# A message-passing layer on one core: three more side pairs, eight chunk columns loaded row by row by SyncE, and a new order on VectorE and ScalarE

**Trace summary.** How to read it: one execution, slowest core, us unless ns; L and a number is a source line. 1 busy time by engine, 2 the same in 40 slices (tenths; PEclk the granted TensorE clock), 3 DMA queues, 4 the chain that set the end, 5 groups by cost and what they waited for, 6 DMA issues and landing times.

```text
span 922.8 us, 21040 instructions
## 1 busy us (share of the span) xinstructions
PE 831.8 (90%) x7362; PEld 739.7 (80%) x7362; DVE 601.5 (65%) x2489; ACT 223.7 (24%) x505; POOL 683.8 (74%) x726
## 2 busy tenths in 40 slices
PE   1499999999999999999998999999999999989984
PEld 1388889888888888988887887777888877878873
DVE  6956666767766666776665666665665666666642
ACT  1313222222221222222221222122222121222221
POOL 7777777777777777777777777777777777777771
PEclk9799999999999999999999999999999999999995
DMA  9233434333333333333333333333333333333210
GB/s 230 70 92 94 96 77 99 94 79 97 94 79 97 96 87 87 96 81 94 94 78 79 96 83 91 95 79 80 95 93 79 96 79 91 82 96 79 55 41 19
DMA packets 79388, 81.23 MB, mean 88 GB/s; under 512 B 55166, under 2 KB 55166, under 8 KB 79280
## 3 DMA queue, kind: packets, MB, share of 16 engines
q0 software_dynamic: 22976, 35.30, 17.9%
q1 hardware_dynamic: 42288, 39.22, 15.2%
q10 hardware_dynamic: 14016, 5.32, 2.4%
HBM read 77.37 MB, written 2.40 MB: 86 GB/s over the span
## 4 chain that ended last, share of the span: by engine, by line
POOL 46%; PE 31%; issue 16%; DVE 4%; DMA 1%; DVEq 1%; ACT 0%; POOLq 0%; ACTq 0%
POOL x_src L302 46%; PE side_ps L755 15%; PE ep L733 7%; PE win_ps L765 5%; PE tp L720 2%; DVE left L460 1%; DVE left L456 1%; DMA x_rows<-in_x 1%; PE win_ps L741 1%; PE node_ps L774 0%; DVE pieces L458 0%; DVEq L606 0%; DVE pieces L462 0%; PE node_ps L781 0%; DVE pieces L454 0%
## 5 line engine op out<-in xcount | busy, mean ns | idle before, releaser
L302 POOL DMA_INDIRECT x_src<-in_x,src_idx x718 | 683.1, 951 | 219.9 <-issue 217.6
L755 PE MATMUL side_ps<-pieces,hots 128*128 128x288 bf16 (+1 forms) x3136 | 417.0, 286 | 0.0
L755 PEld LDWEIGHTS side_ps<-pieces,hots 128*128 128x128 bf16 (+1 forms) x3136 | 307.2, 98 | 71.0 <-DVE hots L512 0.2
L512 DVE TENSOR_SCALAR hots<-side_off 128x256 bf16<-128x256 int16 (+1 forms) x1568 | 254.4, 249 | 1.1
L534 DVE TENSOR_TENSOR msg<-ep,x_src 128x384 f32<-128x384 f32 x196 | 103.1, 551 | 149.5 <-DMA x_src<-in_x,src_idx 116.4
L733 PE MATMUL ep<-w_edge_t,attr_t 97*128 97x96 f32 x1564 | 189.2, 274 | 4.6 <-ACT attr_t L343 4.6
L733 PEld LDWEIGHTS ep<-w_edge_t,attr_t 97*128 97x128 f32 x1564 | 184.5, 193 | 7.5 <-ACT attr_t L343 5.1
L343 ACT ACTIVATE attr_t<-tp 96x512 f32<-96x512 f32 x196 | 104.4, 581 | 322.7 <-PE tp L720 322.7
L765 PE MATMUL win_ps<-onehot,msg 128*96 128x96 f32 x1564 | 151.7, 251 | 26.1 <-DVE side_off L501 23.3
L765 PEld LDWEIGHTS win_ps<-onehot,msg 128*96 128x96 f32 x1564 | 145.7, 167 | 32.5 <-issue 27.5
L720 PE MATMUL tp<-ident,attr 128*96 128x128 f32 (+1 forms) x782 | 102.3, 274 | 4.0 <-issue 4.0
(11 more groups left out here) (59 smaller groups left out, 202.8 us busy)
## 6 DMA issues: line engine op xcount, KB each, us to landing
attr<-in_edge_attr SPq DMA_DIRECT2D x97, 384.0 KB
x_src<-in_x,src_idx POOLq DMA_INDIRECT x718, 2.5
x_rows<-in_x ACTq DMA_DIRECT2D x4, 576.0 KB, 9.2
out<-y ACTq DMA_DIRECT2D x48, 48.0 KB
src_idx<-in_src SPq DMA_DIRECT2D x97, 4.0 KB
dst_idx<-in_dst SPq DMA_DIRECT2D x97, 4.0 KB
dst_rows<-in_dst ACTq DMA_DIRECT2D x1, 384.0 KB, 6.8
attr<-in_edge_attr SPq DMA_DIRECT2D x1, 252.0 KB
```

The source lines that it names most:

```text
L302: nc.gpsimd.indirect_dma_start(out=x_src[0:pc, s, k, :], out_offset=None, in_=x, in_offset=bass.IndirectOffsetOnAxis(ap=src_idx[s][0:pc, k ...
L512: nc.vector.tensor_scalar(hots[0:at, b, :, :], side_off[i % 2][0:at, :, :], float(P * b), None, ALU.is_equal).then_inc(hot_made, 1)
L755: last = nc.tensor.matmul(side_ps[:, c, 0:PIECES * F], hots[0:at, b, c, :], pieces[0:at, b, :, :], start=(b == 0), stop=(b == XT))
```

**Old kernel.**

| what | value |
|---|---|
| time, median of 3 runs | 926.24 us (925.53 to 927.28) |
| the profiled execution's own time | 924.65 us |
| its span | 922.8 us |
| TensorE matmul busy | 831.8 us (90%) |
| VectorE busy | 601.5 us (65%) |
| ScalarE busy | 223.7 us (24%) |
| GpSimd busy | 683.8 us (74%) |
| mean DMA rate | 88 GB/s |

**Computes.**

```python
x, src, dst, edge_attr  # x: 6250 x 96 f32; 100,000 edges, dst sorted ascending
ea = edge_attr @ W_edge.T + b_edge
msg = relu(x[src] + ea)                                  # 100,000 x 96
aggr = segment_sum(msg, dst, num_segments=6250)
h = (1.0 + eps) * x + aggr
h = relu(h @ W1.T + b1) @ W2.T + b2
out = layernorm(x + h)                                   # no scale, no shift, eps 1e-5
```

**Change tried.** The number of pairs goes from 32 to 35. In eight further chunks GpSimd leaves out the last column; SyncE loads that column's sources as one row, reads them into registers, and loads the 128 rows of x one by one, twelve for each chunk of its loop; VectorE adds that column in an operation of its own. On VectorE the copy of a pair's sources (take_side) moves one chunk earlier, to behind the hots, and add_chunk moves from ahead of the second group of hots to behind the wait for the window sum. On ScalarE root moves behind the two copies. The store of the last tile is split: ScalarE stores 96 rows of it, SyncE the last 10.

```diff
--- before.py
+++ after.py
@@ -17,8 +17,10 @@
 W = 96
 SLOTS = 6
 TAKEN = 2
-PAIRS = 32
+PAIRS = 35
 PIECES = 3
+ROW_TILES = 8
+ROWS_EACH = 12
 BATCH = 7
 LN_EPS = 1e-5
 
@@ -68,13 +70,25 @@
         for n in range(parts):
             (after_project if n % 2 else after_turn)[begin + n // 2] = (i, cut[n], cut[n + 1])
 
+
+    rowed = []
+    for q in range(ROW_TILES):
+        c = SLOTS + -(-P * (q + 1) // ROWS_EACH) - 2
+        while c in pair_of:
+            c += 1
+        rowed.append(c)
+    row_tile_of = {t: q for q, t in enumerate(rowed)}
+    assert len(row_tile_of) == ROW_TILES and max(rowed) < LAST
+
     def shape_of(t):
 
         return (PL, KL) if t == LAST else (P, K)
 
     def pooled(t):
 
-        return KL if t == LAST else (K - TAKEN if t in pair_of else K)
+        if t == LAST:
+            return KL
+        return K - TAKEN if t in pair_of else (K - 1 if t in row_tile_of else K)
 
     def uses(t):
 
@@ -101,6 +115,9 @@
     def tile_rows(j):
 
         return P if j < XT else XREST
+
+
+    SPREAD = XREST - XREST % 16
 
     def summed_by(j):
 
@@ -120,6 +137,8 @@
         dst_idx = [sb(f"dst_idx{s}", [P, K], I32) for s in range(SLOTS)]
         attr = [sb(f"attr{s}", [P, K, F]) for s in range(SLOTS)]
         x_src = sb("x_src", [P, SLOTS, K, F])
+        row_src = [sb(f"row_src{m}", [1, P], I32) for m in range(2)]
+        x_row = [sb(f"x_row{m}", [P, F]) for m in range(2)]
         side_f = sb("side_f", [P, TAKEN])
         side_off = [sb(f"side_off{m}", [P, TAKEN, P], I16) for m in range(2)]
         hots = sb("hots", [P, TILES, TAKEN, P], BF16)
@@ -187,11 +206,15 @@
         attr_loaded = [sem(f"attr_loaded{s}") for s in range(SLOTS)]
         gathered = [sem(f"gathered{s}") for s in range(SLOTS)]
         last_gathered = sem("last_gathered")
+        row_src_loaded = [sem(f"row_src_loaded{m}") for m in range(2)]
+        row_loaded = [sem(f"row_loaded{m}") for m in range(2)]
         rows_loaded = [sem(f"rows_loaded{j}") for j in range(3)]
         weight_loaded = [sem(f"weight_loaded{j}") for j in range(3)]
         bias_loaded = [sem(f"bias_loaded{j}") for j in range(3)]
         x_loaded = [sem(f"x_loaded{j}") for j in range(PARTS + 1)]
         eps_loaded = sem("eps_loaded")
+        end_stored = sem("end_stored")
+        sp_steps = sem("sp_steps")
         stored = [sem(f"stored{m}") for m in range(2)]
 
         iotas_made = sem("iotas_made")
@@ -218,6 +241,7 @@
         copied = sem("copied")
         projected = sem("projected")
         added = sem("added")
+        row_added = sem("row_added")
         relued = sem("relued")
         dst_taken = sem("dst_taken")
         rel_made = sem("rel_made")
@@ -265,6 +289,33 @@
                              edge_attr[bass.ds(t * CHUNK, pc * kc), :].rearrange("(p k) f -> p k f", k=kc)
                              ).then_inc(attr_loaded[s], 16)
 
+            def load_row_src(q):
+
+                first = rowed[q] * CHUNK + K - 1
+                with nc.allow_non_contiguous_dma(reason="a column of a chunk's sources as one row"):
+                    sp.dma_start(row_src[q % 2][:],
+                                 src[first:rowed[q] * CHUNK + CHUNK:K].rearrange("(a e) -> a e", a=1)
+                                 ).then_inc(row_src_loaded[q % 2], 16)
+
+            def load_rows(low, high):
+
+                while low < min(high, ROW_TILES * P):
+                    q, p = low // P, low % P
+                    n = min(high - low, P - p)
+                    if p == 0:
+                        sp.wait_ge(row_src_loaded[q % 2], 16 * (q // 2 + 1))
+                        if q >= 2:
+                            sp.wait_ge(added, 2 * rowed[q - 2] + 2)
+                    _, rows = nc.values_load_multi_w_load_instructions(
+                        row_src[q % 2][0:1, p:p + n], engines=[mybir.EngineType.SP], min_val=0, max_val=N - 1,
+                        skip_runtime_bounds_check_because="every source is a row of x")
+                    for r in range(n):
+                        sp.dma_start(x_row[q % 2][p + r:p + r + 1, :], x[bass.ds(rows[r], 1), :]
+                                     ).then_inc(row_loaded[q % 2], 16)
+                    low += n
+                    if low % P == 0 and q + 2 < ROW_TILES:
+                        load_row_src(q + 2)
+
             load_src(0)
             sp.wait_ge(src_loaded[0], 16)
             load_rest(0)
@@ -275,6 +326,8 @@
                 sp.wait_ge(x_loaded[j], 16)
             for t in range(2, SLOTS):
                 load_rest(t)
+            for q in range(2):
+                load_row_src(q)
             for t in range(SLOTS, CHUNKS):
                 u = t - SLOTS
                 sp.wait_ge(gathered[t % SLOTS], gathered_by(u))
@@ -284,6 +337,11 @@
                 sp.wait_ge(turned, 2 * u + 2)
                 sp.wait_ge(dst_taken, u + 1)
                 load_rest(t)
+                load_rows(u * ROWS_EACH, u * ROWS_EACH + ROWS_EACH)
+            sp.wait_ge(y_ready, TILES)
+            sp.dma_start(out[XT * P + SPREAD:N, :], y[XT % 2][SPREAD:XREST, :]).then_inc(end_stored, 16)
+            sp.wait_ge(end_stored, 16)
+            sp.sem_inc(sp_steps, 1)
 
         @block.gpsimd
         def _(pool):
@@ -366,7 +424,7 @@
                                      ).then_inc(std_ready, 1)
 
             def store(j):
-                n, m = tile_rows(j), j % 2
+                n, m = min(tile_rows(j), SPREAD if j == XT else P), j % 2
                 act.wait_ge(y_ready, j + 1)
                 act.dma_start(out[j * P:j * P + n, :], y[m][0:n, :]).then_inc(stored[m], 16)
 
@@ -374,11 +432,11 @@
                 j, before = node_of(t), node_of(t - 1)
                 if t == CHUNKS:
                     before = None
-                if before is not None:
-                    root(before)
                 if t < CHUNKS:
                     copy_half(t, 0)
                     copy_half(t, 1)
+                if before is not None:
+                    root(before)
                 if t >= 1:
                     relu_half(t - 1, 0)
                     relu_half(t - 1, 1)
@@ -531,6 +589,13 @@
                 pc, kc = shape_of(t)
                 k0, k1 = h * HALF, min(kc, h * HALF + HALF)
                 dve.wait_ge(projected, 2 * t + h + 1)
+                if h == 1 and t in row_tile_of:
+                    k1 = K - 1
+                    m = row_tile_of[t] % 2
+                    dve.wait_ge(row_loaded[m], 16 * P * (row_tile_of[t] // 2 + 1))
+                    nc.vector.tensor_tensor(msg[t % 2][:, k1, :], ep[h][:, (k1 - k0) * F:HALF * F], x_row[m][:],
+                                            ALU.add).then_inc(row_added, 1)
+                    dve.wait_ge(row_added, row_tile_of[t] + 1)
                 nc.vector.tensor_tensor(msg[t % 2][0:pc, k0:k1, :],
                                         ep[h][0:pc, 0:(k1 - k0) * F].rearrange("p (k f) -> p k f", f=F),
                                         x_src[0:pc, t % SLOTS, k0:k1, :], ALU.add).then_inc(added, 1)
@@ -604,8 +669,6 @@
                 begun = begun_at(t)
                 if t >= 1:
                     node = dve.value_load(chunk_base_i[0:1, t - 1:t], min_val=0, max_val=TAIL)
-                if begun is not None:
-                    take_side(begun)
                 if t < CHUNKS:
                     take_dst(t, chunk_base[:, t:t + 1], dst_rel[t % 2])
                     if t >= 2:
@@ -616,8 +679,8 @@
                     norm(before)
                 if t in after_project:
                     make_hots(after_project[t])
-                if t < LAST:
-                    add_chunk(t, 1)
+                if begun_at(t + 1) is not None:
+                    take_side(begun_at(t + 1))
                 if begun is not None:
                     offset_side(begun)
                 if t + 1 in after_turn:
@@ -629,20 +692,20 @@
                     if t >= 2:
                         dve.wait_ge(window_added, t - 1)
                     add_window(node)
+                if t < CHUNKS:
+                    add_chunk(t, 1)
                 if j is not None:
                     residual(j)
                 if t >= LAST:
                     norm(j)
-                if t == LAST:
-                    add_chunk(t, 1)
 
             def all_windows(t):
 
                 begun = begun_at(t)
-                if begun is not None:
-                    take_side(begun)
                 if t in after_project:
                     make_hots(after_project[t])
+                if begun_at(t + 1) is not None:
+                    take_side(begun_at(t + 1))
                 if t < CHUNKS:
                     add_chunk(t, NB)
                 if begun is not None:
```

**Forecast.** GpSimd was taken as the bound, TensorE 18.6 us behind. Chunk 96's window: 885 + 39 - 25 + 30 = 929, 25 us later; with 2 us back and some 5 us off, 944 us, between 914 and 957.

**After the run.** Run time stayed within half a per cent, up by 0.26%.

| | before | after |
|---|---|---|
| time, median of 20 runs each | 925.62 us (923.91 to 928.13) | 928.24 us (926.80 to 929.46) |
| ratio after / before | | 1.0026, 95% interval 1.0018 to 1.0033 |
| the profiled execution's own time, span | 924.65, 922.8 us | 928.97, 927.2 us |
| TensorE matmul busy | 831.8 us | 863.9 us |
| last gather starts | 903.44 us | 889.82 us |

What follows compares the result with a forecast made beforehand.

Steps and rivals of the forecast that it cites:

- The reserve: TensorE against GpSimd's gathers: at 8.63 us a chunk it would reach chunk 96's window at 885, not 903.56; 18.6 us in hand.
- Three more pairs: TensorE's pair matmuls: 98 more for each pair at 2.12 us for 16, 13 us a pair, 39 us.
- The earlier take_side: VectorE's copy of a pair's sources: moving it removes TensorE's 0.81 us wait for side_f once a pair, about 25 us.
- The moved adds: VectorE's adds before the hots: 1.06 us later, TensorE waits about 0.8 us some 38 times, 30 us.
- The sum for the window of chunk 96: Start of chunk 96's window sum: 885 + 39 - 25 + 30 = 929, 25 us later than before.
- waits that are partly absorbed: Correction to the forecast time: some 5 us taken off because waits are partly absorbed.
- The row loads fit into a chunk: SyncE's 1,024 row loads, twelve issues a chunk, taken to fit into a chunk; if not, the time is longer still.
- 14 gathers fewer: GpSimd: 6 gathers fewer by three more pairs, 8 by SyncE's row loads; 14 x 1.25 = 17.5 us.
- The smaller store and a denser tail: End of the kernel: the smaller last store and denser tail give 2 us back.
- The rival: TensorE: hots stay early enough, it runs without gaps at 8.8 us a chunk, 917 us; chance of faster 0.31.

**Why the prediction was wrong.**

The changed kernel took 928.24 us against 925.62 us, ratio 1.0026. Forecast were 944 us and a range of 914 to 957. The direction and the mechanism were right; the loss was 2.6 us, and the forecast of about 18 us was some seven times too large.

**Main cause, shown.** The place of VectorE's add_chunk turned a gain into a loss. With only that put back in the changed kernel the time was 913.3 us, 15 us less than with it and 12 us less than the kernel before. That kernel has every gain of the change: the waits for side_f gone, GpSimd's 14 gathers fewer. Moved alone in the kernel before, it took the time from 926.5 to 938.2 us. VectorE works in order; between the end of one window sum and the hots for TensorE it now has about 1 us of adds more, and TensorE stood 38 times for these hots, 18.8 us in all. With the adds back the waits were 1.3 us, and the window sum of chunk 96 came 17.5 us earlier.

**Step by step.**

- *The reserve: GpSimd bounds, and TensorE could take 18.6 us more before it set the time.* The bound was right. The reserve was put too low: it rested on three chunks at 8.63 us carried over 84 chunks. In the trace before TensorE's pace over chunks 0 to 42, while it caught up, was (417.15 - 57.88) / 42 = 8.55 us, which gives 879 and not 885 for chunk 96. And the last step before it carries no pair matmuls: after the change it lasted 909.41 - 904.68 = 4.7 us instead of 8.9. Together TensorE had 28 us in hand, not 18.6. TensorE's waits behind late gathers in the kernel before, 23.3 us from 479 us on, point the same way. This is the first failed step, 10 us.
- *Three more pairs cost TensorE 39 us.* The pairs' matmuls rose from 417.0 to 454.0 us, 37 us. With the three pairs alone the kernel took 930.2 us against 925.6, its window sum of chunk 96 at 910.42, where 879 + 37 less the 4 us of the light last step is 912.
- *The earlier take_side removes 25 us of waits for side_f, 0.81 us a pair.* The waits fell from 25.3 to 4.6 us, 20.7 us; the one left comes before the first chunk, where the change moves nothing. The other 31 were 0.66 us on average, not the 0.81 of the one that was read. No kernel moved take_side alone; between the kernel with three pairs alone and the change with the adds put back the window sum came 18.5 us earlier, with these waits as the one large difference, beside the row loads and the order on ScalarE.
- *The moved adds make TensorE wait some 38 times for hots, 0.8 us each, 30 us.* The number of waits was met, 38. The size wasn't: 18.8 / 38 = 0.49 us, between 0.23 and 0.94. The forecast took the full 1.06 us of the adds less a margin of 0.2 us, read from one chunk, for all of them. This is the second failed step, 11 us.
- *The sum for the window of chunk 96.* Measured terms: 879 - 4 + 37 - 20.7 + 18.8 = 910, and it came at 909.41; the forecast had 929. From there to the end it was 17.8 us, 19.2 before, so the span is 927. The 5 us that the forecast took off for waits that are partly absorbed had no row behind them; that they brought it nearer to the result was luck.
- *The row loads fit into a chunk.* Right: 4.85 us of 8.86. They do no harm that can be measured: without them the kernel took 929.7 us. Of the 10 us that their eight gathers would take, about 1.5 showed.
- *14 gathers fewer, 17.5 us less for GpSimd.* The last gather started 13.6 us earlier; the mean gather had grown from 951 to 957 ns. With the adds where they are this bought nothing, as the window sum of chunk 96 came 5.9 us later.
- *The smaller store and a denser tail at the end give 2 us back.* The tail was 1.5 us shorter, but not by the store: from the issue of the last store to the end of the span it is 922.8 - 917.22 = 5.6 us before and 927.2 - 921.54 = 5.7 us after. The kernel with three pairs alone, with its store whole, has 18.0 us from that window sum to the end.
- *The rival: 917 us if the hots stay early.* That is close to the run with the adds put back, 913.3 us; there both engines were at the end together.

What stays open: the move of root behind the copies on ScalarE was never tried by itself. The runs with the adds put back scatter more (907.89 to 915.50 us over four) than those of the changed kernel, and why isn't shown. Whether three more pairs still help once the adds are back isn't settled: 913.3 us with 35 pairs and 915.8 us with 32, with ratio intervals that overlap (0.9813 to 0.9897, 0.9867 to 0.9900).

**What to carry to other kernels.**

In this kernel two engines lay within 3% of each other. In such a case relief for the bound one pays only up to the other's reserve: take that reserve from the pace over dozens of steps in which the second engine bounds, and look at what the last steps leave out. An operation that nobody waits for soon should not stand, on an engine that works in order, between the event that starts the step and what the critical engine takes next; here 1 us of adds in that place cost 12 to 15 us in all. In the changed kernel with 32 pairs, where with the adds back the gathers bound to the end, that place still cost 7.7 us (923.6 against 915.8 us).

**What the runs showed of the hardware.**

A gather normally occupies GpSimd for 0.94 us, but in the main loop of the changed kernel with 32 pairs some took up to 2.3 us, and without the row loads up to 2.65 us. Each of the 14 and 20 gathers over 1.02 us there lay beside a group of hots on VectorE; the timeline has one of 2.30 us that starts with a group of 16 and ends with it:

```profile
...
698.73 0.94 POOL L360 DMA_INDIRECT x_src<-in_x,src_idx  x1 [0.30 <-issue]
...
699.90 2.25 DVE L570 TENSOR_SCALAR hots<-side_off 128x256 bf16<-128x256 int16 x16
699.97 2.30 POOL L360 DMA_INDIRECT x_src<-in_x,src_idx  x1 [0.30 <-issue]
...
```

Whether long groups of hots make it worse isn't clear. Where the adds split the hots into groups of about eight, 4 gathers of the main loop were over 1.02 us in the kernel before, 13 with the three pairs alone, 11 and 19 in the two runs with the adds put back, and the longest took 1.59 to 1.76 us. Where they stand in groups of 16, it was 12 in the changed kernel, with the longest 1.62 us, and 12 to 20 in the other three, with the longest 2.30 to 2.65 us. So the longest gathers stood beside long groups, but the number doesn't separate the two. Most gathers beside hots keep their 0.94 us; that the moment at which they meet decides is inferred. The Trainium skill, "SBUF — State Buffer", section "SBUF: two separate sides", says that VectorE in a two-port mode locks GpSimd out of a shared port, so that GpSimd can't write the descriptors of its DMA. The gather of 2.30 us beside its group of hots agrees with that rule if the hots run in such a mode, which no run here shows. Summed over the main loop the excess is 1.8 us before, 4.6 us after and 19.4 us in the profiled run without the row loads, whose last gather started only at 913.21 us.

TensorE's clock fell in the middle of the run in one kernel and not in another: in the changed kernel with 32 pairs, after waits of 0.69 and 2.59 us, the same 16 matmuls took 4.02 instead of 2.12 us, with a granted clock of 0.79 over those 10 us. In the changed kernel with 35 pairs, whose 38 waits for hots were at most 0.94 us, it was 1.00 from 120 to 900 us. With 32 pairs TensorE's matmuls were busy for 839.6 us against 828.6 us with the adds back, for the same 7362 matmuls. The Trainium skill, "TensorE: Matmul & The Clock Gate", section "What's actually happening", states that the clock follows how busy the array was, between half and full rate; the 4.02 us against 2.12 us for the same matmuls agree.
